# Decoder kernel: last sine of the first FFN in halves, one table set, latent norm from the row variance, six early attention units

**Profiler page.** How to read it: one execution, slowest core, us unless ns; L and a number is a source line. 1 busy time by engine, 2 the same in 40 slices (tenths; PEclk the granted TensorE clock), 3 DMA queues, 4 the chain that set the end, 5 groups by cost and what they waited for, 6 DMA issues and landing times. The chain is left out here.

```text
span 378.6 us, 5605 instructions
## 1 busy us (share of the span) xinstructions
PE 311.9 (82%) x1726; PEld 233.6 (62%) x1726; DVE 302.4 (80%) x741; ACT 220.3 (58%) x502; POOL 200.8 (53%) x239
## 2 busy tenths in 40 slices
PE   5858496767788989687878989978899989999992
PEld 2646495555464737443436966645688667989872
DVE  0898999995777779899999999999949434744934
ACT  4666333341255779577768546768556656765741
POOL 2499997662413131599899999788402700100111
PEclk9988589998999999989996999999999999999997
DMA  8900000000000003335544544544100000000001
GB/s 264 420 28 2 1 1 2 0 1 2 0 0 3 0 0 117 103 100 155 169 125 130 170 110 141 162 132 137 43 2 0 0 2 1 3 0 2 10 18 29
DMA packets 11525, 24.45 MB, mean 65 GB/s; under 512 B 1231, under 2 KB 2255, under 8 KB 11239
## 3 DMA queue, kind: packets, MB, share of 16 engines
q1 hardware_dynamic: 11495, 24.09, 20.1%
HBM read 23.50 MB, written 0.59 MB: 64 GB/s over the span
## 5 line engine op out<-in xcount | busy, mean ns | idle before, releaser
L1059 POOL TENSOR_TENSOR arena<-arena 128x512 f32<-128x512 f32 x63 | 80.0, 1280 | 26.4 <-DVE arena L695 25.0
L695 DVE TENSOR_TENSOR_SCAN arena<-arena,ps 128x512 f32<-128x512 f32 x64 | 77.2, 1207 | 0.1
L1328 ACT ACTIVATE arena<-arena,neg_a 128x508 f32<-128x508 f32 x64 | 43.2, 711 | 8.1 <-DVE arena L695 7.0
L1801 PE MATMUL ps<-first_in,arena 128*128 128x128 f32 x256 | 41.0, 284 | 4.4 <-POOL arena L1059 4.3
L688 DVE TENSOR_TENSOR ps<-arena,ps 128x512 f32<-128x512 f32 x64 | 43.1, 674 | 0.1
L1801 PEld LDWEIGHTS ps<-first_in,arena 128*128 128x128 f32 x256 | 32.3, 146 | 15.2 <-POOL arena L1059 8.7
L722 DVE TENSOR_REDUCE arena<-ps 128x2 f32<-128x496 f32 x32 | 21.4, 667 | 25.1 <-PE ps L1847 25.0
L1100 POOL TENSOR_TENSOR rstd<-veps,mhalf 128x4 f32<-128x4 f32 (+2 forms) x6 | 4.8, 809 | 68.8 <-DVE veps L810 35.8
L1785 PE MATMUL ps<-arena,pick_wide 96*128 96x512 bf16 x64 | 25.3, 400 | 14.9 <-DVE arena L695 14.5
L1626 PE MATMUL ps<-arena,first_in 128*128 128x128 f32 (+1 forms) x192 | 25.8, 296 | 13.9 <-POOL arena L933 13.9
L1626 PEld LDWEIGHTS ps<-arena,first_in 128*128 128x128 f32 x192 | 24.6, 209 | 16.6 <-POOL arena L933 16.5
(11 more groups left out here) (291 smaller groups left out, 798.6 us busy)
## 6 DMA issues: line engine op xcount, KB each, us to landing
arena<-c_rows_dram SPq DMA_DIRECT2D x64, 256.0 KB, 3.2
fold_in<-in_fold_dram SPq DMA_DIRECT2D x1, 2056.0 KB, 11.1
late_in<-in_late_dram SPq DMA_DIRECT2D x1, 1423.5 KB, 16.8
early_in<-in_early_dram SPq DMA_DIRECT2D x1, 921.5 KB, 12.9
xres<-in_x_dram SPq DMA_DIRECT2D x1, 512.0 KB, 13.5
kv_ctx<-in_context_dram SPq DMA_DIRECT2D x1, 480.0 KB, 6.9
first_in<-in_first_dram SPq DMA_DIRECT2D x1, 465.0 KB, 3.9
rows_in<-in_rows_dram SPq DMA_DIRECT2D x1, 384.0 KB, 14.0
```

The lines of the kernel that those rows point to most:

```text
L695: nc.vector.tensor_tensor_scan(hist[:, q % NBUF], fade[:, q % NFADE], chain(q), 0.0, ALU.mult, ALU.add).then_inc(S("scan"), 1)
L1059: tt(seen[:, q % NBUF], hist[:, q % NBUF], c_wide[:, q % NBUF], ALU.mult).then_inc(S("read_out"), 1)
L1328: act(fade[:, q % NFADE].rearrange("p (b t) -> p b t", t=T)[:, :, 1:], dt[:, n, cols(g)].rearrange("p (b t) -> p b t", t=T)[:, :, 1:], ACT ...
L1801: ins = mm(y_bank(p // NS)[:, b * T:(b + 1) * T], seen[:, p % NBUF, b * T:(b + 1) * T], ident, is_transpose=True, start=False, stop=last a ...
```

**Old kernel.**

| what | us |
|---|---|
| time, median of 2 runs (379.35 and 381.85) | 380.6 |
| the profiled execution's own time | 380.4 |
| its span | 378.6 |
| busy: TensorE matmul | 311.9 (82%) |
| busy: VectorE | 302.4 (80%) |
| busy: ScalarE | 220.3 (58%) |
| busy: GpSimd | 200.8 (53%) |
| GpSimd's product with C, L1059, one of 63 | 1.280 |
| VectorE's scan, L695, one of 64 | 1.207 |
| VectorE's drive, L688, one of 64 | 0.674 |
| VectorE's maximum of an attention unit, L722, one of 32 | 0.667 |
| ScalarE's scaling of a unit, L1389, two instructions | 0.89 |

**Computes.**

```python
# layer 0, FFN
hidden = x @ W1 + b1
imag = w_imag * sin(theta + hidden * 0.1)
q = hidden + (cos(theta) * w_real + sin(theta) * w_imag) * imag * 0.1
out = relu(q) @ W2 + b2
# layer 1, state-space scan: 256 channels x 16 states
u, z = silu-branch and gate branch of x @ W_in + b_in;  u = silu(u)
Bm, Cm = split(u @ W_x + b_x);  dt = softplus(u @ W_dt + b_dt)
h = h * exp(dt * A) + (dt * u) * Bm;  y = sum(h * Cm) + D * u
x = layernorm(x + (y * silu(z)) @ W_out + b_out)
# layer 1, perceiver attention: 8 heads of 128, 248 keys
ln = (x - mean(x)) * rsqrt(var(x) + 1e-5) * g_lat + b_lat      # norm of the normed x
q = ln @ Wq + bq;  k, v = split(concat(norm(ctx), ln) @ Wkv + bkv)
out = softmax(q k / sqrt(128)) v @ Wo + bo
```

**Patch.**

- The last block of sine angles is reduced and passed through the sine in two halves; the rows of half 0 are turned, copied and projected in pairs of batches. The first product for the step sizes goes to another PSUM bank and waits for six of the eight gates.
- ScalarE's table set that serves SiLU is named ahead of the first sine, and no longer ahead of the first SiLU.
- The scale of the latent norm is `(var * (1 + eps) + eps * eps) ** -0.5`, made from the variance of the rows ahead of the norm; the latents come straight from those rows, ahead of the normed rows.
- Six units of the attention in place of four stand in the loop, on earlier steps, and their scaling is done by GpSimd instead of ScalarE.

```diff
-        EARLY = 4
+        EARLY = 6
...
-        QUERY_STEPS = [NK4 + k for k in (12, 13, 14, 16, 17, 22, 24, 26)]
+        QUERY_STEPS = [NK4 + k for k in (9, 10, 11, 13, 14, 16, 17, 19)]
...
+            def latent_variance(g):
+
+                h = slice(g * HB, (g + 1) * HB)
+                ts(lat_rstd[:, h], mv[:, h, 1], 1 + EPS, EPS * EPS, ALU.mult, ALU.add)
...
+            def last_fraction(m):
+
+                ve.wait_ge(S("angle"), 7 + m)
+                ve.wait_ge(S("fraction"), 2 + m)
+                at = slice(m * 512, (m + 1) * 512)
+                whole, turns = s3_t[:, 1, at], s3_ang[:, 3, at]
+                then(ts(whole, turns, ROUND, None, ALU.add))
+                stt(turns, whole, ROUND, turns, ALU.subtract, ALU.subtract).then_inc(S("fraction"), 1)
+
             fraction(0)
             fraction(1)
             gate3(0)
             gate3(1)
             fraction(2)
+            last_fraction(0)
             landed(3, 0, 0)
-            fraction(3)
+            last_fraction(1)
...
             def latents(g):
                 ve.wait_ge(S("lat_rstd"), g + 1)
                 for b in range(g * HB, (g + 1) * HB):
-                    ts(kv_lat[:, b], xrow[:, 0, b], lat_rstd[:, b:b + 1], None, ALU.mult).then_inc(S("normed"), 1)
+                    ts(kv_lat[:, b], xrow[:, 0, b], mv[:, b, 0:1], lat_rstd[:, b:b + 1], ALU.subtract, ALU.mult).then_inc(S("normed"), 1)
...
-                if q == NK4 + 15:
-                    shift(0)
-                if q == NK4 + 17:
-                    inverse5(0).then_inc(S("inverse5"), 1)
-                if q == NK4 + 18:
-                    shift(1)
-                if q == NK4 + 20:
-                    inverse5(1).then_inc(S("inverse5"), 1)
                 if q == NK4 + 20:
                     gate_turned(2)
-                if q == NK4 + 23:
-                    shift(2)
-                if q == NK4 + 25:
-                    inverse5(2).then_inc(S("inverse5"), 1)
-                if q == NK4 + 27:
-                    shift(3)
-                if q == NK4 + 29:
-                    inverse5(3).then_inc(S("inverse5"), 1)
-                    shift(4)
+                for u, (q_max, q_sum) in enumerate(((12, 14), (15, 17), (18, 20), (21, 23), (23, 25), (25, 27), (27, NS * 2))):
+                    if q == NK4 + q_sum:
+                        inverse5(u).then_inc(S("inverse5"), 1)
+                    if q == NK4 + q_max:
+                        shift(u)
...
             def latent_scale(g):
 
                 h = slice(g * HB, (g + 1) * HB)
-                po.wait_ge(S("rstd"), halves(4, g))
-                then(tt(lat_rstd[:, h], rstd[:, h], rstd[:, h], ALU.mult))
-                then(tt(lat_rstd[:, h], lat_rstd[:, h], mv[:, h, 1], ALU.mult))
-                then(ts(lat_rstd[:, h], lat_rstd[:, h], EPS, None, ALU.add))
-                tt(lat_rstd[:, h], lat_rstd[:, h], mhalf[:, h], ALU.pow).then_inc(S("lat_rstd"), 1)
+                po.wait_ge(S("var"), halves(4, g))
+                return tt(lat_rstd[:, h], lat_rstd[:, h], mhalf[:, h], ALU.pow)
+
+            def scaled5(u):
+
+                po.wait_ge(*after("inverse5", u + 1))
+                for h in range(2):
+                    ins = ts(s5_p[:, u % 2, h], s5_p[:, u % 2, h], s5_rden[:, u % 2, h:h + 1], None, ALU.mult)
+                ins.then_inc(S("prob5"), 1)
...
+                    step(latent_scale(0))
+                    then(ts(mean_rstd[:, 0:HB], mv[:, 0:HB, 0], -1.0, None, ALU.mult))
+                    tt(lat_mean[:], mean_rstd[:, 0:HB], lat_rstd[:, 0:HB], ALU.mult).then_inc(S("lat_rstd"), 1)
                     power(4, 0)
-                    then(ts(mean_rstd[:, 0:HB], mv[:, 0:HB, 0], -1.0, None, ALU.mult))
                     po.wait_ge(S("rstd"), halves(4, 0))
                     tt(mean_rstd[:, 0:HB], mean_rstd[:, 0:HB], rstd[:, 0:HB], ALU.mult).then_inc(S("mean_rstd"), 1)
...
-                if q == NK4 + 17:
+                if q == NK4 + 13:
                     scaled_latents(0, 0)
-                if q == NK4 + 20:
+                if q == NK4 + 16:
                     scaled_latents(0, 1)
+                for u, q_u in enumerate((15, 18, 21, 24, 26, 28)):
+                    if q == NK4 + q_u:
+                        scaled5(u)
...
+            table_of(ACT.Silu)
             act(s3_sin, s3_th, ACT.Sin).then_inc(S("theta_sin"), 1)
...
-            sine(3)
-            columns_out(3, 0)
-            table_of(ACT.Silu)
+            for m in range(2):
+                ac.wait_ge(S("fraction"), 4 + m)
+                ins = act(s3_ang[:, 3, m * 512:(m + 1) * 512], s3_ang[:, 3, m * 512:(m + 1) * 512], ACT.Sin, scale=-2 * PI_F)
+            ins.then_inc(S("sine"), 1)
+            for m in range(2):
+                ac.wait_ge(S("turned"), 2 * B + 2 * (m + 1))
+                act(xcol[:, 2 * m:2 * m + 2], bank(4 - 3 * m)[:, 0:2 * T].rearrange("p (b t) -> p b t", b=2),
+                    ACT.Copy).then_inc(S("xcol"), 1)
...
-            def scaled5(u):
-
-                ac.wait_ge(*after("inverse5", u + 1))
-                for h in range(2):
-                    ins = act(s5_p[:, u % 2, h], s5_p[:, u % 2, h], ACT.Copy, scale=s5_rden[:, u % 2, h:h + 1])
-                ins.then_inc(S("prob5"), 1)
...
+                if q == NK4 + 6:
+                    ac.wait_ge(S("lat_rstd"), 1)
+                    for b in range(HB):
+                        act(kv_lat[:, b], bank(4)[:, b * D:(b + 1) * D], ACT.Identity, bias=lat_mean[:, b:b + 1],
+                            scale=lat_rstd[:, b:b + 1]).then_inc(S("normed"), 1)
+                if q == NK4 + 8:
+                    latents_out(0)
...
-                if q == NK4 + 16:
-                    exponentials(0)
-                if q == NK4 + 18:
-                    scaled5(0)
-                if q == NK4 + 19:
-                    exponentials(1)
-                    turned_out(0)
-                if q == NK4 + 21:
-                    scaled5(1)
-                if q == NK4 + 24:
-                    exponentials(2)
-                    turned_out(1)
-                if q == NK4 + 26:
-                    scaled5(2)
-                if q == NK4 + 28:
-                    mixed_out(0)
-                    exponentials(3)
-                if q == NK4 + 29:
-                    turned_out(2)
-                if q == NK4 + 30:
-                    scaled5(3)
-                    exponentials(4)
-                if q == NK4 + 31:
-                    mixed_out(1)
+                for u, (q_exp, q_turn, q_mix) in enumerate(((13, 16, 21), (16, 19, 23), (19, 22, 25), (22, 25, 27), (24, 27, 32),
+                                                            (26, 32, 32), (28, 32, 32))):
+                    if q == NK4 + q_exp:
+                        exponentials(u)
+                    if q == NK4 + q_turn:
+                        turned_out(u)
+                    if q == NK4 + q_mix:
+                        mixed_out(u)
...
-            turn_half(3, 0)
-            pe.wait_ge(S("xcol"), 5)
-            for n in range(NH):
-                project4(n, 0, 4 + n, "u_mm")
+            for b in range(HB):
+                pe.wait_ge(S("normed"), normed(3, b + 1))
+                turn(bank(4 - b // 2 * 3)[:, b % 2 * T:(b % 2 + 1) * T], xrow[:, 1, b], ident).then_inc(S("turned"), 1)
+            for m in range(2):
+                pe.wait_ge(S("xcol"), 5 + m)
+                for n in range(NH):
+                    ins = mm(bank(4 + n)[:, 2 * m * T:2 * (m + 1) * T], W("w_in")[:, n * P:(n + 1) * P], xcol[:, 2 * m:2 * m + 2],
+                             start=True, stop=True)
+                    if m:
+                        ins.then_inc(S("u_mm"), 1)
...
-            pe.wait_ge(S("gated"), 2 * NF)
+            pe.wait_ge(S("gated"), 6)
             for n in range(NH):
                 pe.wait_ge(S("u_in"), n + 1)
-                ins = steps(0, 3, n)
+                ins = steps(0, 0, n)
             ins.then_inc(S("dt_mm"), 1)
+            pe.wait_ge(S("gated"), 2 * NF)
...
-                if NK4 + 5 <= q < NK4 + 10:
+                if NK4 + 5 <= q < NK4 + 7:
                     stay_awake(2, 6)
-                if q == NK4 + 10:
+                if q == NK4 + 7:
                     turn_latents(0)
                 if q + 1 in QUERY_STEPS:
                     query(0, QUERY_STEPS.index(q + 1))
...
-                if q == NK4 + 14:
-                    similar(0)
-                if q == NK4 + 17:
-                    similar(1)
-                if q == NK4 + 18:
-                    turn_probabilities(0)
                 if q == NK4 + 19:
                     turn_back(2)
                 if q == NK4 + 22:
                     pe.wait_ge(S("y_gated"), NH + 1)
-                    similar(2)
-                if q == NK4 + 23:
-                    turn_probabilities(1)
-                if q == NK4 + 26:
-                    similar(3)
-                if q == NK4 + 27:
-                    mix_context(0)
```

(79 more changed lines are left out.)

**Forecast.** The prediction took ScalarE's chain to bound the prelude, VectorE the loop and TensorE the tail. It summed 380.6 - 0.8 - 5.2 + 1.4 + 1.5 = 377.5 us, range 373.3 to 381.5 us.

**Effect.** Change in run time: +5.0%.

| | before | after |
|---|---|---|
| time, median (us) | 381.8 (10 runs, 379.3 to 386.4) | 401.7 (11 runs, 396.7 to 404.0) |
| ratio to before, 95% interval | | 1.050 (1.044 to 1.056) |
| the profiled execution's own time / span | 380.4 / 378.6 | 402.3 / 400.5 |
| TensorE, VectorE, ScalarE, GpSimd busy | 311.9, 302.4, 220.3, 200.8 | 325.0, 302.4, 216.0, 209.8 |

The change makes the kernel slower by 5.0%. A kernel has faster and slower runs, some 5 us apart, and every ratio compares the means of each kernel's runs within 1.5% of its fastest, so it differs a little from the ratio of the medians. VectorE does the same 302.4 us of work, so what came in addition on it is waiting.

What follows compares the result with a forecast made beforehand.

Steps and rivals of the forecast that it cites:

- The prelude: Before the loop, with the table load gone and turns in pairs, the first SiLU starts sooner: 0.8 us off.
- The tail: After the loop, where TensorE is the limit, two units of 2.59 us moved into the loop take 5.2 us off.
- VectorE's added work: In the loop, where VectorE is the limit, two more maxima and two more inverses cost about 1.4 us.
- the room that the prediction gave it: In the loop, TensorE has 5.3 us idle, about what two more units need.
- GpSimd's lag passed on by TensorE: In the loop, history buffers absorb part; TensorE's in-order wait for scaled probabilities passes the rest to VectorE: 1.5 us.
- The prediction's own rival: In the loop, GpSimd's lag paid in full, about 1.2 us per unit, over 8 us, near 383 us; no separate chance.
- The early units and the latent norm: Latent chain ahead of the attention units: not on the path, only makes earlier steps possible; no time assigned.

**Why the prediction was wrong.**

The main cause of the measured outcome: the change gave the scaling of the six attention units in the loop to GpSimd, behind the product of the same step, and TensorE's in-order program asks for the result at that very step (the turn of the probabilities), ahead of a spread of B that VectorE needs one step on. From scan 48 to scan 63, the last quarter of the 64 scans, the loop took 50.07 us, before 28.25 us. With only the scaling put back on ScalarE, the changed kernel took 380.6 us in place of 401.7 us.

**The prelude: right.** The prediction took 0.8 us off for the table load that was gone and the turns in pairs. From the exponential of the state decay, the last landmark ahead of the changed code, to the first scan it took 40.13 us before and 39.00 us after; the three kernels with the new prelude that were run besides took 39.00 to 39.01 us, and the one with the old prelude 40.13 us. So it is 1.1 us.

**The tail: right in mechanism, nearly in size.** Two units of 2.59 us out of a tail that TensorE limits were to give 5.2 us. Scan 63 to the end took 109.35 us before and 104.52 us after, 4.8 us less; with the scaling on ScalarE it was 105.77 us, 3.6 less, with TensorE's granted clock at 0.93 from 275 to 300 us, where it was 1.00 before.

**VectorE's added work: right.** 1.4 us were put on two more maxima and inverses. With the scaling back on ScalarE the loop took 122.09 us from scan 0 to scan 63, before 120.42 us: 1.7 more. TensorE had the room that the prediction gave it: in the last quarter of that loop it was busy 24.82 of 28.89 us.

**The step that failed: GpSimd's lag passed on by TensorE, put at 1.5 us.** The prediction let four history buffers absorb part of GpSimd's lag, and put 1.5 us on what TensorE's wait for the scaled probabilities passes on to VectorE. That measured 21 us, by the kernel with the scaling back on ScalarE. The price of one instruction was no mistake: estimated at 1.0 us, it measured 0.90 us, 10.7 us for twelve. The mistake was to compare amounts. The prediction set the 12 us against GpSimd's 9.9 us of idle time and went by the difference. With TensorE's turn two steps later GpSimd did all of this work, busy 30.00 of 30.00 us in the last part of the loop, and the kernel took 382.7 us. What counted was the moment of the result. The scaling of step q comes after scan q, the product (1.28 us) and two instructions (1.78 us), so about 3.1 us after the end of scan q at best; then come the turn and the spread of B for drive q + 3 (a drive is VectorE's product that makes the input of a scan), which VectorE, at 1.71 us a step, wants 1.71 us after the end of scan q. Each unit is late by at least 1.4 us plus the turn. The first stop of the drive was 2.18 us long. On ScalarE the same scaling took 0.89 us and waited for no scan or product of its step, and VectorE's drives stood 0.3 us in all. With the scaling on GpSimd ahead of the product the kernel took 384.6 us: some 17 of the 21 us come from standing behind the product of the step and the scan that this waits for. The kernel before, with nothing changed but its four scalings given to GpSimd, shows the same within one run (393.6 us): the drive stood 3.16 us where the turn stands at the step of the scaling, and did not stand behind the two turns that come two steps later.

The prediction's own rival came nearer: GpSimd's lag paid in full at each of the six units, 1.2 us a unit, near 383 us. Measured were 21 us for the six, 3.5 us a unit. The rival left out two things. First, the delay goes around. The unit's next scores stand behind the turn too, VectorE's maximum waits for these, and that holds back the scan for which GpSimd's next product waits; the stops of VectorE ahead of the maxima of the later units are 1.57, 3.94 and 2.92 us, and the last one ahead of the drive is 4.67 us. Second, TensorE was granted less clock after such stops (3.41 us ahead of 275.80 us, 4.28 us ahead of 290.99 us): 0.90 from 240 to 275 us, 0.83 and 0.77 from 275 to 285 and 285 to 300 us, where it was 1.00 before. The four matmul instructions of a unit's scores took 1.86 us at 276.45 us in place of 1.00 us. By the Trainium skill (PSUM — Partial Sum Buffer, section "Engine vs sequencer instructions") the queues of ScalarE, VectorE and GpSimd are strictly first in, first out, and matmuls start and complete in program order; by that rule a wait at the turn holds all that stands behind it, and the trace agrees: the turn that waited 2.76 us started at 283.90 us, the scores behind it at 284.39 and the spread of B at 285.23 us. How the 21 us divide between the ring and the clock was not separated. From scan 48 to scan 63 TensorE's matmuls were busy 32.55 us, and 24.82 us with the scaling on ScalarE, so I estimate that no more than about 8 us of the 21 are slower matmuls.

**The early units and the latent norm.** The prediction said that the latent chain is off the path and only makes earlier steps possible. No run changed it by itself; with everything but the placement kept, the kernel was at a ratio of 0.994 (0.988 to 1.000) to before. So what is good in the change is worth about 0.6%, 2.3 us, barely clear of the noise, and the parts of its profile (-1.1, +1.7, -3.6) add up to 3.0 us.

**What to carry to other kernels.**

When work moves to another engine, its idle time says only whether the work fits. Ask also behind what the moved instruction stands in its new queue, who asks for its result in an in-order queue and at which step, and what stands behind that request; write down both moments. Here a result 1.4 us late per unit, on a ring of four engines, cost 21 us, where the amount of work had suggested 1.5, and moving it ahead of its neighbour in the queue brought 17 us of it back, asking two steps later 19 us. Ask for the result of a side task in a loop a step or two after it can be ready: with that slack in time an engine busy 30.00 of 30.00 us cost the loop 0.4 us.

**What the runs showed of the hardware.**

- TensorE's granted clock answered to the waits: in the last quarter of the loop it was 1.00 with the scaling on ScalarE (246 to 275 us) and with the turn two steps later (241 to 271 us), and 0.84 in the changed kernel (246 to 296 us). With four scalings on GpSimd in the kernel before, it was 0.86 in the 25 us behind the loop. By the Trainium skill (TensorE: Matmul & The Clock Gate, section "Loop structure matters more than you think") a long wait for a DMA between matmuls lets the clock drop to 4/8 of full speed, the lower of its two levels (1.2 and 2.4 GHz). Here the waits are for another engine, and the trace agrees: the same four matmuls took 1.00 us, and 1.86 us behind a stop of 3.41 us.
- GpSimd's multiplication by a factor from memory took 0.90 us for 248 columns and 0.60 to 0.71 us for 128 columns (three places of the kernel before), so the time grows by less than the columns. GpSimd busy without a break beside VectorE (241 to 271 us, with the turn two steps later) left VectorE's drive at 0.675 us in that stretch, before 0.671, and its steps without other work at 1.71 us.
- The same code ahead of the change took 108.7 us in one execution and 113.5 us in another, with TensorE's clock from 50 to 108 us at 0.97 and 0.85.
